# Centring half of an output weight on GpSimd, with the mean's product moved behind the projection

### Which function is being tuned?

```python
x = x + xattn(layernorm(x), ctx, ctx)        # softmax attention over 2048 rows; ends with  out @ Wo + bo
x = x + attn(layernorm(x), W_Q, W_K, W_V)    # Q, K, V from the centred, scaled rows
x = x + ffn(layernorm(x), W_r, W_k, W_v, mu_r, mu_k)

def layernorm(x, eps=1e-05):
    m = mean(x); v = var(x)                  # over the 512 features
    return (x - m) / sqrt(v + eps)
```

### Which lines change?

GpSimd scales the row sums of the second half of `Wo` to means and subtracts them from the rows of `Wo` in place, so that the second half's projection gives values whose mean over the features is already taken off. VectorE's subtraction of the mean from `res_cen` goes away. The product with `wo_mean` stays, since the residual needs the mean later (`mean1_set`), but TensorE does it after the projection instead of before it, and VectorE waits for it after the square.

```diff
+        wo_avg = place("wo_avg", [P, MPH])
...
         # output_half(h), on TensorE
                 if h:
-                    pe.wait_ge(S["wo_mean"], 1)
-                    for i in range(MPH):
-                        last = pe.matmul(ps[:, 0, 0:TP], wo_mean[:, i, :], a_t[:, MPH + i, :], start=i == 0, stop=i == MPH - 1)
-                    last.then_inc(S["y_mean_mm"], 1)
+                    pe.wait_ge(S["wo_centred"], MPH)
                 for m in range(KT):
                     bank = 6 if h == 0 else 7 if m < KT // 2 else 2
                     for i in range(MPH):
...
                     if m == KT - 1 or h and m == KT // 2 - 1:
                         last.then_inc(S["y_mm"], 1)
+                if h:
+                    pe.wait_ge(S["wo_mean"], 1)
+                    for i in range(MPH):
+                        last = pe.matmul(ps[:, 0, 0:TP], wo_mean[:, i, :], a_t[:, MPH + i, :], start=i == 0, stop=i == MPH - 1)
+                    last.then_inc(S["y_mean_mm"], 1)
...
         # VectorE
-            dve.wait_ge(S["y_mean_mm"], 1)
-            link(dve.tensor_tensor(res_cen[:, :, :], res_cen[:, :, :], tiles_over(ps[:, 0, 0:TQ], KT), ALU.subtract))
             halves = [slice(h * KT // 2, (h + 1) * KT // 2) for h in range(2)]
             for h, o in enumerate(halves):
                 dve.wait_ge(S["y_mm"], 2 + h)
...
             dve.tensor_tensor(sq[:, :, :], cen[:, :, 0:TQ], cen[:, :, 0:TQ], ALU.mult).then_inc(S["sq_set"], 1)
+            dve.wait_ge(S["y_mean_mm"], 1)
             dve.tensor_tensor(std[:, 0, :], std[:, 0, :], ps[:, 0, 0:TQ], ALU.add).then_inc(S["mean1_set"], 1)
...
         # GpSimd
             key_rest(2)
             key_rest(3)
+            pool.tensor_scalar(wo_avg[:, :], wo_sum[:, :], 1.0 / D, None, ALU.mult).then_inc(S["wo_avg"], 1)
+            pool.wait_ge(S["wo_avg"], 1)
+            for i in range(MPH):
+                pool.tensor_scalar(w_sb["wo"][:, MPH + i, :], w_sb["wo"][:, MPH + i, :], wo_avg[:, i:i + 1], None,
+                                   ALU.subtract).then_inc(S["wo_centred"], 1)
```

More of the change, by code:

```diff
@@ L230, in perceiver @@
             "p_hi_set p_lo_set acc_set acc_hi_set acc_lo_set acc_scaled pv_mm pv_last sum_mm u_act u_dve o_mm a_set bv_added y_mm y_mean_mm "
-            "res_half wo_sum wo_mean x2_whole under_set same_set cen_split mix_split relu_split proj_q proj_k proj_v km_set spread_mm "
+            "res_half wo_sum wo_mean wo_avg wo_centred x2_whole under_set same_set cen_split mix_split relu_split proj_q proj_k proj_v km_set spread_mm "
             "ek_sub ek_exp eq_sub eq_exp ksum_mm k_rows q_rows q_last eq_set rows_zero k_top r_k_set v_rows_t vt_mm v_copied g_mm g_set "
```

### Where does the old version spend its time?

One profiled execution on the slowest core, in us unless ns is written; L12 is line 12 of the kernel. 1 busy time (PEld: TensorE's weight loads), 2 busy tenths in 40 slices (PEclk: granted clock), 3 DMA queues, 4 the chain that ended last, 5 costly groups with the idle time before them and its releaser, 6 DMA issues.

```text
span 147.7 us, 3095 instructions; the slowest of 8 cores (145.9 to 147.7 us)
## 1 busy us (share of the span) xinstructions
PE 140.2 (95%) x1268; PEld 136.9 (93%) x1269; DVE 116.0 (79%) x220; ACT 85.3 (58%) x144; POOL 15.9 (11%) x34
## 2 busy tenths in 40 slices
PE   7999999999999999999999999999999889989980
PEld 7989999999999999999999999999999789956970
DVE  0467195988799999796699999999989759869870
ACT  4176437876686588712776682616662449866400
POOL 4200000000000000050000020299000100210000
PEclk9999999999999999999999999999999999999997
DMA  4999999998000000059999300351707000000000
GB/s 75 251 297 339 344 317 339 333 339 286 4 7 0 0 0 4 0 140 308 262 308 315 162 0 4 93 191 20 268 18 266 0 2 4 0 0 4 0 4 18
DMA packets 4477, 19.67 MB, mean 133 GB/s; under 512 B 752, under 2 KB 1008, under 8 KB 2544
## 3 DMA queue, kind: packets, MB, share of 16 engines
q1 hardware_dynamic: 4464, 19.48, 41.9%
HBM read 19.41 MB, written 0.07 MB: 132 GB/s over the span
## 4 chain that ended last, share of the span: by engine, by line
PE 77%; DMA 7%; DVE 4%; SPq 3%; ACT 3%; issue 2%; DVEq 0%
PE ps L457 10%; PE ps L451 10%; PE ps L452 10%; PE ps L417 9%; PE ps L421 9%; PE ps L413 9%; DMA ct_raw<-in_ctx_t 7%; PE ps L351 3%; PE ps L495 3%; PE ps L339 3%; PE ps L534 2%; PE ps L363 1%; SPq L273 1%; PE ps L388 1%; ACT k_t L838 1%
## 5 line engine op out<-in xcount | busy, mean ns | idle before, releaser
L451 PE MATMUL ps<-p_hi,cr_hi 128*128 128x264 f32 x120 | 31.0, 289 | 0.0
L452 PE MATMUL ps<-p_hi,cr_lo 128*128 128x264 f32 x120 | 30.4, 284 | 0.0
L452 PEld LDWEIGHTS ps<-p_hi,cr_lo 128*128 128x128 f32 x120 | 22.6, 189 | 0.0
L451 PEld LDWEIGHTS ps<-p_hi,cr_hi 128*128 128x128 f32 x120 | 22.6, 188 | 0.0
L413 PE MATMUL ps<-qp_hi,ct_hi 128*128 128x264 f32 x128 | 21.6, 289 | 0.0
L417 PE MATMUL ps<-qp_hi,ct_lo 128*128 128x264 f32 x128 | 21.1, 285 | 0.1
L421 PE MATMUL ps<-qp_lo,ct_hi 128*128 128x264 f32 x128 | 20.8, 284 | 0.0
L457 PE MATMUL ps<-p_lo,cr_hi 128*128 128x264 f32 x120 | 19.5, 285 | 0.0
L722 ACT ACTIVATE sc<-ps 128x264 f32<-128x264 f32 x32 | 12.4, 390 | 11.9 <-PE ps L421 11.1
L417 PEld LDWEIGHTS ps<-qp_hi,ct_lo 128*128 128x128 f32 x128 | 17.7, 188 | 0.3 <-DVE ct_lo L932 0.3
L413 PEld LDWEIGHTS ps<-qp_hi,ct_hi 128*128 128x128 f32 x128 | 17.8, 188 | 0.1
(11 more groups left out here) (216 smaller groups left out, 239.9 us busy)
## 6 DMA issues: line engine op xcount, KB each, us to landing
cr_raw<-in_ctx_r SPq DMA_DIRECT2D x4, 1024.0 KB, 22.7
ct_raw<-in_ctx_t SPq DMA_DIRECT2D x3, 1024.0 KB, 14.8
wq_sb<-in_wq SPq DMA_DIRECT2D x4, 256.0 KB, 6.4
wkt_sb<-in_wkt SPq DMA_DIRECT2D x4, 256.0 KB, 8.2
w_q_sb<-in_w_q SPq DMA_DIRECT2D x1, 1024.0 KB, 6.2
w_k_sb<-in_w_k SPq DMA_DIRECT2D x1, 1024.0 KB, 9.7
wv_sb<-in_wv SPq DMA_DIRECT2D x1, 1024.0 KB, 13.8
wo_sb<-in_wo SPq DMA_DIRECT2D x1, 1024.0 KB, 15.9
```

Source lines behind the costliest of these rows:

```text
L451: pe.matmul(o, cr_hi[:, t, d], hi, start=t == 0, stop=False)
L452: pe.matmul(o, cr_lo[:, t, d], hi, start=False, stop=False)
```

### How fast was the old version?

| | before |
|---|---|
| time, median of 3 runs | 150.24 us (149.88 to 150.75) |
| profiled execution: its own time | 149.6 us |
| profiled execution: span of the slowest core | 147.7 us (cores 145.9 to 147.7) |
| TensorE busy | 140.2 us (95%) |
| VectorE busy | 116.0 us (79%) |
| ScalarE busy | 85.3 us (58%) |
| GpSimd busy | 15.9 us (11%) |
| chain that ended last, by engine | PE 77%, DMA 7%, DVE 4%, ACT 3% |

### Did it help?

The edit saved 0.55% of the run time.

The kernel after took 149.17 us (median of 21 runs, 148.74 to 150.31), the kernel before 150.14 us (median of 21 runs, 149.43 to 150.85). The ratio is 0.9945, 95% interval 0.9925 to 0.9964: 0.83 us less, by the interval 0.54 to 1.13 us less (each times 150.14 us). The ratio is taken from all runs; the two medians alone differ by 0.97 us, inside the interval. The profiled execution after took 149.5 us with a span of 147.6 us on its slowest core; before it was 149.6 and 147.7 us.

A forecast was written before the change was run, and what follows sets the result against it. The prediction took the alternating TensorE and VectorE waits between attention and key projection as the bound. The shift of 0.4 to 0.45 us, with nothing for the lost subtraction, gave 149.8 us, range 149.2 to 150.5.

The forecast's parts named there:

- Four passes leave the front of the projection: Before the key projection on TensorE: four passes of 0.114 us go, 0.46 us, counted as a shift of 0.4 to 0.45 us.
- VectorE also loses a subtraction: On VectorE ahead of the keys: the mean's subtraction goes, but it ran while TensorE was projecting, so it gives nothing.
- The mean's product fills what was idle on TensorE: Between projection and keys: four passes from near 119.9 us end near 120.4 to 120.5, just when the keys are released.
- The second half of the split is in time: During the key projection of 1.96 us: the split's second half, due about 0.5 us after the first, comes in time.
- GpSimd's work is done 12 us before it is needed: On GpSimd: a tiny product and two 128x512 subtractions, sized from a 2.29 us pair, end near 105.7 us.
- The rival: VectorE's weight splitting beside GpSimd: some 2 us slower against 0.94 us idle, time about 150.9 us; slower by over 0.5%: 0.11.

### Why was the prediction right in its direction and too small in its sum?

The forecast was 149.8 us, 0.4 to 0.45 us less than before, with 0.69 for a change within half a per cent and 0.2 for a faster one beyond it. The kernel took 149.17 us against 150.14 us, ratio 0.9945 (0.9925 to 0.9964), so the gain of 0.83 us came out near twice the forecast, and its interval lies on both sides of half a per cent. The 0.45 us of the forecast lie below the gain's interval of 0.54 to 1.13 us, and 149.17 us is at the lower end of the forecast's range of 149.2 to 150.5 us: the direction was right, the sum was short of a term.

The main cause: the way from the last copies into `a_t` to the start of the key projection shrank from 3.48 to 2.85 us on every core, 0.63 us (all such times count from the start of the first of these copies). Two things did it, and each alone was measured to give 0.43 us: four matrix passes, the mean's product, left the front of the output projection, and VectorE's addition of that projection no longer waits for a subtraction of VectorE's own as well. Together they give less than their sum, since the mean's product, moved behind the projection, now holds TensorE until the keys start.

- *Four passes leave the front of the projection, 0.4 to 0.45 us.* Right. With VectorE's subtraction kept and only the mean's product moved behind, the keys started at 3.05 us, 0.43 us earlier than before.
- *VectorE also loses a subtraction, but it ran while TensorE was still projecting, so that gives nothing.* This is the step that failed: the term was put at nothing and was worth 0.43 us. With the subtraction gone and the mean's product in front as before, the keys also started at 3.05 us. The operation was indeed beside the projection: put back with its result in a tile that nobody reads and without a wait for its end, it cost nothing (2.85 us, as after). The same with the wait for its end cost the whole again (3.05 us). So the wait was the price: the first addition waited for the subtraction's end and for the projection, and started 0.44 us late although both had come. With a one-column memset between the two, which took over the wait for the subtraction, the addition was on time again (1.70 us instead of 2.15 us), the subtraction still there. The trace before had shown this: the addition started 0.47 us after the eighth pass of the projection had ended at about 119.64 us, with VectorE idle, and its chain puts 0.41 us of this down to nothing that VectorE waited for. The forecast carried that lag along as if it belonged to the projection.
- *The mean's product fills what was idle on TensorE and ends just when the keys are released.* The place was right, the coincidence not: the keys were ready 0.24 us before it was done. The first addition came 0.88 us earlier, and 0.63 us of that reached the keys.
- *The second half of the split is in time.* Right: the 48 passes of the key projection took 1.97 us, 1.96 us before, without a gap.
- *GpSimd's work is done 12 us before it is needed.* Sized too small without harm: 0.41 and 5.07 us instead of 2.3 us, a size that was read from two subtractions of another form; done 9.3 us before its use.
- *The rival: GpSimd slows VectorE's weight splitting by some 2 us.* The mechanism was there, at a fifth of the size: one split took 1.63 instead of 1.21 us, and the idle time behind it, 0.94 us, fell to 0.52 us. Nothing later moved.

What stays open: the stretch accounts for 0.63 us; the difference to 0.83 us is within the interval of the total and was not traced to anything.

### What carries over to other kernels?

When an instruction starts well after everything it waits for, find out which of its waits costs that before pricing anything around it: here the lag of 0.44 us went with a second wait at the instruction, and was worth as much as taking four matrix passes out of the chain. An operation that runs in the shadow of another engine can still cost by the wait that its result brings to the critical instruction; drop the operation, or let a small one in between take that wait. Measure it each time: other instructions of this kernel with two waits were not late. And work that is moved behind the critical step goes into the gap that the step leaves: once the step is quicker than forecast, the moved work is what ends last.

### What did the runs show of the hardware?

VectorE's first addition with two waits, one for its own preceding result and one for TensorE, started 0.47 to 0.48 us after the projection's eighth pass in three kernels: the kernel before, the kernel after with a subtraction put back on VectorE, and the same with its result in a tile that nobody reads and its end waited for. With the wait for TensorE alone it started 0.04 us after that pass in four: the kernel after, the same with the mean's product back in front, with a subtraction whose end is not waited for, and with a one-column memset between subtraction and addition. The chain of the kernel before shows what lies between (DVEq is VectorE's sequencer):

```profile
119.67 0.02 DVEq L1148
119.70 0.41 issue
```

L1148 is the wait for the projection. It became an instruction of its own, a semaphore instruction ahead of the addition, and 0.41 us pass between its end and the addition. The two late experiments have this instruction too, with the same 0.41 us behind it; in the four kernels without the lag there is none at this place.

Not every instruction with two waits is late. In the kernel before, an operation at L932 waits for VectorE's preceding result and for ScalarE, also behind a semaphore instruction (L930), and started at 26.04 us, 0.10 us after ScalarE's end:

```profile
24.88 1.06 ACT L707 ACTIVATE ct_hi<-ct_raw 128x1024 fp32r<-128x1024 f32 x1
26.04 1.23 DVE L932 TENSOR_TENSOR ct_lo<-ct_raw,ct_hi 128x1024 fp32r<-128x1024 f32 x1 [0.20 <-ACT ct_hi L707]
```

The instruction that reads the keys' sums (L1181, 127.60 us) waits for TensorE's product and for GpSimd, and started 0.04 us after that product's end; there the semaphore instruction (L1180) holds the wait for GpSimd and was done at 126.9 us:

```profile
127.60 0.30 DVE L1181 TENSOR_REDUCE km<-ps 128x33 f32<-128x132 f32 x1 [0.37 <-PE ps L624]
```

```profile
127.14 0.42 PE L624 MATMUL ps<-ek,const 128*128 128x132 f32 x2
```

So that the second wait makes this addition late is shown; why 0.41 us pass behind the semaphore instruction here, and not at L932, was not tried and stays open. The Trainium skill, page "Perfetto Trace Analysis", section "Identifying Dependency Chains", says that an instruction which waits on several engines may get EventSemaphore instructions with the further conditions put ahead of it. The trace agrees: L1148 is such an instruction, here for a wait on TensorE beside one on VectorE's own result.

GpSimd's two equal subtractions of 128x512 took 3.44 and 1.64 us, the first while VectorE worked on operations with both inputs in SBUF, one of which took 0.42 us longer:

```profile
104.32 3.44 POOL L1346 TENSOR_SCALAR wo_sb<-wo_sb,wo_avg 128x512 f32<-128x512 f32 x1
...
107.75 1.64 POOL L1346 TENSOR_SCALAR wo_sb<-wo_sb,wo_avg 128x512 f32<-128x512 f32 x1
```

The Trainium skill, page "SBUF — State Buffer", section "SBUF: two separate sides", describes a port pair that such a VectorE operation and a GpSimd operation take in turns, each for a whole instruction, the other being blocked. The lengths fit it in that both engines were slower beside each other (3.44 against 1.64 us, 1.63 against 1.21 us), but the trace does not show a whole instruction waited out: the split that began at 106.33 us ended at 107.96 us, 0.20 us after GpSimd's first subtraction, though the same split took 1.21 us in the kernel before, where GpSimd was idle, and the split that began at 108.47 us took 1.23 us, as before, while GpSimd's second subtraction ran until 109.39 us. No run here separated the two engines.
